# Both layer norms' scalings on GpSimd, and another table for the order of the side work

## The edit

The scalings of `xn` and `x2` (`normalise`, seven instructions each per image) go from VectorE to GpSimd, where they stand behind the roots. In GpSimd's order the first four of `x2` stand in unit 5, behind `layernorm2(c, 1)`, which waits for the statistics of projections 2 and 3. The table FILLS is another one: no two steps of `ps_a` stand next to each other within a unit (units 10 and 14 hold two with a step of `ps_c` between), `conv` 6 is no longer split, and most of q and k comes two to three units later. The last group's `divide` is spread over units 1 and 2, and the logarithm and exponential before it (`guess`) lie in different units. On VectorE `divide`, `weights` and `gelu` come behind a unit's side steps; before, they came ahead of them.

```diff
         FILLS = (
-            (("y", 0), ("conv", 4)), (("y", 1), ("xnT", 0), ("conv half", 5)), (("y", 2), ("conv", 5), ("y", 3)),
-            (("proj", 0), ("xnT", 1), ("conv half", 6)), (("proj", 1), ("conv", 6)), (("proj", 2), ("v", 0), ("proj", 3)),
-            (("v", 1), ("x2T", 0)), (("xnT", 2), ("x2T", 1), ("xnT", 3)), (("logits", 0), ("qk", 0)),
-            (("lT", 0), ("qk", 1), ("x2T", 2)), (("x2T", 3), ("qk", 2)), (("logits", 1), ("qk", 3)),
-            (("lT", 1), ("qk", 4)), (("qk", 5),), (("v", 2), ("cT", 0), ("v", 3)), (("disp", 0), ("conv half", 0)),
-            (("xt", 0), ("conv", 0)), (("xt", 1), ("conv half", 1)), (("hidden", 0), ("conv", 1)),
-            (("cT", 1), ("conv", 2)), (("conv", 3), ("yt", 0)))
-        A_FROM, C_FROM = 15, 3
+            (("y", 0), ("conv", 3)), (("y", 1), ("conv", 4)), (("y", 2), ("xnT", 0), ("y", 3)),
+            (("proj", 0), ("conv half", 5)), (("conv", 5), ("proj", 1)), (("proj", 2), ("xnT", 1), ("proj", 3)),
+            (("x2T", 0), ("conv", 6)), (("x2T", 1), ("v", 0)), (("logits", 0), ("v", 1)),
+            (("lT", 0), ("xnT", 2), ("x2T", 2)), (("xnT", 3), ("x2T", 3), ("qk", 0)), (("logits", 1), ("qk", 1)),
+            (("lT", 1), ("qk", 2)), (("v", 2),), (("v", 3), ("cT", 0), ("qk", 3)), (("disp", 0), ("qk", 4)),
+            (("xt", 0), ("qk", 5)), (("xt", 1), ("conv half", 0)), (("hidden", 0), ("conv", 0)),
+            (("cT", 1), ("conv", 1)), (("conv", 2), ("yt", 0)))
+        A_FROM, C_FROM = 17, 3
...
+            GUESS = ((6, 8), (15, 16), (20, 0))
+            GUESSED = lambda i, u: i if u >= NT - 1 else i - 1
...
-            NORM1 = (0, AT["conv", 6] + 1)
             NORM2 = (AT["proj", 1] + 1, AT["proj", 3] + 2)
-            WEIGHTS, GELU = AT["lT", 1] + 2, AT["hidden", 0] + 1
+            WEIGHTS, GELU = AT["disp", 0] - 1, AT["hidden", 0] + 1
+            DIVIDE = {9: (0, 0, 1), 10: (0, 2), 17: (1, 0, 1), 18: (1, 2), 1: (2, 0, 1), 2: (2, 2, 3)}
...
-                    if u % NT == 1 and live(b):
-                        for part in range(4 if g == NG - 1 else 3):
-                            divide(b, g, part)
-                    if u == WEIGHTS and live(i - 1):
-                        weights(i - 1)
-                    if u == GELU and live(i - 1):
-                        gelu(i - 1, 1)
-                        gelu(i - 1, 2)
-                    for part in range(2):
-                        if u == NORM2[part] and live(i - 1):
-                            factor2(i - 1, part)
-                            normalise(x2, h2, mv2, sc2[:, 1], part, "x2_ready")
-                        if u == NORM1[part] and live(i + 1):
-                            dve.wait_ge(sem["ln1_pool"], upto("ln1_pool", i + 1, 2 * part + 2))
-                            normalise(xn, h[:, (i + 1) % 3], mv, rstd, part, "xn_ready")
...
+                    for part in range(2):
+                        if u == NORM2[part] and live(i - 1):
+                            factor2(i - 1, part)
+                    if u in DIVIDE and live(i if u >= NT else i - 1):
+                        for part in DIVIDE[u][1:]:
+                            divide(i if u >= NT else i - 1, DIVIDE[u][0], part)
+                    if u == WEIGHTS and live(i - 1):
+                        weights(i - 1)
+                    if u == GELU and live(i - 1):
+                        gelu(i - 1, 1)
+                        gelu(i - 1, 2)
...
+            def normalise(dst, src, agg, factor, part, ready):
+                for tile in groups[part]:
+                    last = G_.tensor_scalar(dst[:, tile], src[:, tile], agg[:, tile, 0:1], factor[:, tile:tile + 1],
+                                            ALU.subtract, ALU.mult)
+                last.then_inc(sem[ready], 1)
...
+                pool.wait_ge(sem["ln1_pool"], upto("ln1_pool", a, 2 * part + 2))
+                pool.wait_ge(sem["a_filled"], upto("a_filled", a - 1, a_nth["xnT", 2 * part + 1]))
+                normalise(xn, h[:, a % 3], mv, rstd, part, "xn_ready")
...
+            def scale2(c, part):
+                pool.wait_ge(sem["ln2_chain"], upto("ln2_chain", c, 4 * part + 4))
+                pool.wait_ge(sem["c_filled"], upto("c_filled", c - 1, c_nth["xt", 1]))
+                normalise(x2, h2, mv2, sc2[:, 1], part, "x2_ready")
...
                         if u == AT["proj", 2 * part + 1] and live(c_image(i, u)):
                             layernorm2(c_image(i, u), part)
+                    if u == AT["proj", 1] + 1 and live(i - 1):
+                        scale2(i - 1, 0)
+                    if u == AT["proj", 3] + 2 and live(i - 1):
+                        scale2(i - 1, 1)
```

More of the change, by code:

```diff
@@ L52 @@
     o_copied=6, o_bcast=6, o_guess=6, o_chain=7, o_ready=3,
-    c_filled=23, c_drained=23, c_chain=23, stats2_done=4, ln2_chain=10, ln2_pool=6, x2_ready=2,
+    c_filled=23, c_drained=23, c_chain=23, stats2_done=4, ln2_aggregated=2, ln2_chain=8, ln2_pool=6, x2_ready=2,
     disp_exp=1, combine_ready=1, comb_exp=1, diag_ready=1,
@@ L621, in step @@
                     following = (i, u + 1) if u + 1 < UNITS else (i + 1, 0)
-                    b, g = (i, u // NT - 1) if u >= NT else (i - 1, NG - 1)
                     for pair in range(2):
@@ L625, in step @@
                             exps(*following, pair)
-                        if u % NT == 0 and live(b):
-                            guess(b, g, pair)
+                    if u == AT["lT", 1] + 2 and live(i - 1):
+                        act.wait_ge(sem["c_chain"], upto("c_chain", i - 1, 2))
+                        nc.scalar.activation(lT[:, 0:N], lT[:, 0:N], ACT.Exp, bias=nmax[:], accum_out=dsum[:])\
+                            .then_inc(sem["disp_exp"], 1)
                     for kind, k in FILLS[u]:
@@ L636, in step @@
                         nc.scalar.activation(lc[:], lc[:], ACT.Exp).then_inc(sem["comb_exp"], 1)
[L637 to L641, removed]
+                    for g in range(NG):
+                        for part in range(2):
+                            if u == GUESS[g][part] and live(GUESSED(i, u)):
+                                guess(GUESSED(i, u), g, part)
             act.preload_act_table_set("natural_log_exp_and_others")
@@ L781, in factor2 @@
                     .then_inc(sem["ln2_chain"], 1)
-                dve.wait_ge(sem["ln2_chain"], upto("ln2_chain", c, 5 * part + 2))
+                dve.wait_ge(sem["ln2_chain"], upto("ln2_chain", c, 4 * part + 1))
                 V.tensor_scalar(sc2[:, 0, span], sc2[:, 0, span], L2_EPS, None, ALU.add).then_inc(sem["ln2_chain"], 1)
-                dve.wait_ge(sem["ln2_chain"], upto("ln2_chain", c, 5 * part + 3))
+                dve.wait_ge(sem["ln2_chain"], upto("ln2_chain", c, 4 * part + 2))
                 V.reciprocal(sc2[:, 0, span], sc2[:, 0, span]).then_inc(sem["ln2_chain"], 1)
-                dve.wait_ge(sem["ln2_chain"], upto("ln2_chain", c, 5 * part + 4))
+                dve.wait_ge(sem["ln2_chain"], upto("ln2_chain", c, 4 * part + 3))
                 V.tensor_tensor(sc2[:, 1, span], sc2[:, 0, span], pow2[:, 0, span], ALU.mult)\
                     .then_inc(sem["ln2_chain"], 1)
[L789 to L795, removed]
             def maxima(a):
@@ L959, in after_fill @@
                     if k % 2:
-                        combine(st2, mv2, "stats2_done", k + 1, "ln2_chain", c, k // 2)
+                        combine(st2, mv2, "stats2_done", k + 1, "ln2_aggregated", c, k // 2)
                 elif fill == ("logits", 1):
@@ L1002, in step @@
                             finish(c_image(i, u), fill)
+                    for fill in FILLS[u]:
                         after_fill(i, u, fill)
@@ L1027, in layernorm1 @@
                 G_.tensor_tensor(rstd[:, span], ve[:, span], const[0:TL, 0, span], ALU.pow).then_inc(sem["ln1_pool"], 1)
+                pool.wait_ge(sem["ln1_pool"], upto("ln1_pool", a, 2 * part + 2))
+                pool.wait_ge(sem["a_filled"], upto("a_filled", a - 1, a_nth["xnT", 2 * part + 1]))
+                normalise(xn, h[:, a % 3], mv, rstd, part, "xn_ready")
             def layernorm2(c, part):
                 span = slice(groups[part][0], groups[part][-1] + 1)
-                pool.wait_ge(sem["ln2_chain"], upto("ln2_chain", c, 5 * part + 1))
+                pool.wait_ge(sem["ln2_aggregated"], upto("ln2_aggregated", c, part + 1))
                 G_.tensor_tensor(ve2[:, 0, span], mv2[:, span, 1], const[0:TL, 3, span], ALU.add)\
```

## What the kernel has to compute

```python
h = tok(x, w, b, cls, pos)                 # 16x16 patches, stride 8: 730 tokens of 192
h = concatenate([h, txt], axis=1)          # + 77 text tokens: 807 tokens
h = h + attn(layernorm(h), ...)            # 12 heads of 16, softmax, output projection
h = h + ffn(layernorm(h), ...)             # l2-normalised tokens, logits against 32 slots,
                                           # softmax over tokens and over slots, gelu expert
def layernorm(x): return (x - mean(x)) / sqrt(var(x) + 1e-5)
```

## Baseline

| | before |
|---|---|
| time, three runs | 3855.12 us (3854.08 to 3856.32) |
| the profiled execution, its span | 3855.03 us, 3853.2 us |
| busy: TensorE, VectorE, ScalarE, GpSimd | 93%, 46%, 63%, 5% |
| chain that ended last: TensorE, VectorE, ScalarE, GpSimd | 76%, 12%, 7%, 2% |
| mean granted TensorE clock | 0.952 |

### Profiler output for the unedited kernel

The page is one execution under the profiler, slowest core; times in us unless marked ns, Lnnn a source line. Parts: engine busy times, 40 slices in busy tenths (PEclk is TensorE's granted clock), DMA queues, the critical chain, the costliest instruction groups (busy, mean ns, idle before and its releaser), DMA issues.

```text
span 3853.2 us, 64223 instructions
## 1 busy us (share of the span) xinstructions
PE 3568.7 (93%) x25800; PEld 1967.8 (51%) x25800; DVE 1784.9 (46%) x5315; ACT 2434.1 (63%) x3297; POOL 190.2 (5%) x325
## 2 busy tenths in 40 slices
PE   4999999999999999999999999999999999999985
PEld 3455555555555555555555555555555555555544
DVE  3344545454445454445454444454444444444443
ACT  0766666666667666667666666666666666676671
POOL 0000000000000000000000000000000000000000
PEclk8999999999999999999999999999999999999986
DMA  3332323232323242323232323232323332323210
GB/s 83 84 78 55 76 59 78 72 84 54 76 59 78 72 85 54 76 59 78 72 76 63 76 59 78 72 72 59 83 55 83 72 69 62 77 62 83 59 33 14
DMA packets 115303, 264.13 MB, mean 69 GB/s; under 512 B 24234, under 2 KB 53208, under 8 KB 114996
## 3 DMA queue, kind: packets, MB, share of 16 engines
q1 hardware_dynamic: 114996, 259.94, 30.2%
HBM read 160.53 MB, written 99.26 MB: 67 GB/s over the span
## 4 chain that ended last, share of the span: by engine, by line
PE 76%; DVE 12%; ACT 7%; issue 2%; POOL 2%; DMA 0%; SPq 0%; DVEq 0%; ACTq 0%
PE ps_o L508 21%; PE ps_s L492 16%; PE ps_a L411 8%; PE ps_a L388 5%; ACT probs L589 5%; PE ps_c L430 3%; PE ps_a L418 3%; PE ps_a L394 3%; PE ps_c L443 3%; PE ps_c L463 2%; PE ps_a L390 2%; PE ps_c L476 2%; PE ps_a L392 2%; POOL pow L1037 1%; PE ps_c L453 1%
## 5 line engine op out<-in xcount | busy, mean ns | idle before, releaser
L589 ACT ACTIVATE probs<-ps_s 115x808 f32<-115x808 f32 (+1 forms) x2688 | 2113.4, 842 | 1077.9 <-PE ps_s L492 1074.6
L508 PE MATMUL ps_o<-probs,v 115*17 115x404 f32 (+1 forms) x10752 | 1089.3, 524 | 1.1 <-ACT probs L589 1.1
L492 PE MATMUL ps_s<-Qs,Ks 48*115 48x404 f32 (+1 forms) x5376 | 896.8, 405 | 35.7 <-ACT probs L589 34.2
L492 PEld LDWEIGHTS ps_s<-Qs,Ks 48*115 48x115 f32 (+1 forms) x5376 | 405.4, 179 | 767.5 <-ACT probs L589 538.1
L508 PEld LDWEIGHTS ps_o<-probs,v 115*17 115x17 f32 (+1 forms) x10752 | 251.4, 98 | 512.3 <-issue 510.9
L388 PE MATMUL ps_a<-w_conv_sb,xa_sb 128*108 128x192 f32 (+1 forms) x896 | 218.8, 371 | 144.1 <-DVE xnT L710 110.7
L411 PE MATMUL ps_a<-xnT,w_qk_sb 96*128 96x404 f32 x768 | 322.3, 545 | 7.5 <-DVE parts L716 6.9
L716 DVE SCALAR_TENSOR_TENSOR parts<-ps_a,b_qk_sb,parts 128x404 fp32r<-128x404 f32 x192 | 122.7, 639 | 330.5 <-ACT parts L606 330.5
L606 ACT ACTIVATE parts<-ps_a,b_qk_sb 128x404 fp32r<-128x404 f32 x192 | 114.7, 598 | 249.6 <-PE ps_a L411 246.6
L388 PEld LDWEIGHTS ps_a<-w_conv_sb,xa_sb 128*108 128x108 f32 (+1 forms) x896 | 142.8, 184 | 181.1 <-DVE xnT L710 125.5
L430 PE MATMUL ps_c<-w_p_sb,oT 128*117 128x192 f32 x896 | 182.7, 345 | 36.3 <-DVE h L868 35.8
(11 more groups left out here) (123 smaller groups left out, 3500.2 us busy)
## 6 DMA issues: line engine op xcount, KB each, us to landing
scr_parts<-parts SPq DMA_DIRECT2D x96, 808.0 KB, 3.3
Qs<-scr_parts SPq DMA_DIRECT2D x576, 101.0 KB, 3.8
Ks<-scr_parts SPq DMA_DIRECT2D x576, 101.0 KB, 5.0
xa_sb<-in_x SPq DMA_DIRECT2D x32, 756.0 KB, 4.7
out<-y SPq DMA_DIRECT2D x32, 486.0 KB
xb_sb<-in_x SPq DMA_DIRECT2D x64, 189.0 KB, 5.2
out<-y SPq DMA_DIRECT2D x32, 60.8 KB
h<-in_txt SPq DMA_DIRECT2D x32, 31.5 KB
```

The costliest lines, as they stand in the source:

```text
L492: last = mm(ps_s[0:m, hf, r, 0:HF], Ks[64 * r:64 * r + kr, buf, pair, TS * tile:TS * tile + m], Qs[64 * r:64 * r + kr, buf, pair, hf * HF: ...
L508: last = mm(ps_o[32 * j:32 * j + HD + 1, hf, 0:HF], v[0:m, b % 2, tile, 4 * g + j], probs[0:m, (b + unit) % 2, j, hf * HF:hf * HF + HF], s ...
L589: nc.scalar.activation(probs[0:m, (b + unit) % 2, 2 * pair:2 * pair + 2, hf * HF:hf * HF + HF], ps_s[0:m, hf, :, 0:HF], ACT.Exp).then_inc( ...
```

## A guess before measuring

TensorE was taken to bound the kernel, through its idle time and clock. Old waits of 4.7 us less 2.5 us of new waiting gave about 2.2 us an image, 70 us in all: 3785 us; predicted 3780, range 3660 to 3860 us.

## On the chip

New time over old: 1.0166, so slower.

| | before | after |
|---|---|---|
| time, first set | 3854.6 us (3853.32 to 3856.32) | 3969.11 us (3919.76 to 4106.09), four executions |
| time, second set, another chip | 3856.77 us (3854.8 to 3860.94) | 3920.81 us (3913.46 to 3950.95), four executions |
| ratio, first and second set | | 1.0166 [1.0103, 1.0230] and 1.0179 [1.0128, 1.0229] |

The change made the kernel slower by 1.7 to 1.8%. The first set's ratio counts a fifth execution besides the four, of 3898.67 us, the shortest of all. The first trace is of the longest execution; the second trace (3927.85 us) is the one to compare with before.

The account below looks back on a forecast made before the run.

Parts of the forecast that it names:

- The waits that go: TensorE's waits for `xnT` before the convolution's next half and `h` before projection 3 go, together 4.7 us an image.
- The place of the new wait: TensorE waits at the transpose of `x2`, whose first four tiles GpSimd scales only behind its roots for projections 2 and 3.
- Its size: GpSimd estimated at 0.4 to 0.6 us a tile, 1.6 to 2.4 us for four; TensorE waits some 2.5 us an image.
- The clock: TensorE's clock keeps falling once an image, behind the new wait; if it stays up, 3 us an image more, about 3690 us.
- The sum as a whole: TensorE's waits: 4.7 less 2.5, about 2.2 us an image, 70 us in 32 images, giving 3785 us.
- The way to the other side: GpSimd takes 1.2 us a tile of `x2`, wait 5.5 us, about 3880 us; slower by over 0.2%: chance 0.13.

## Looking back

### Why the prediction was wrong

The main cause of the slowdown is that GpSimd scales the first four tiles of `x2` too late, at 1.00 us a tile, while TensorE stands: 160 us in 32 images, more than the new table won. They stand behind GpSimd's roots for projections 2 and 3 and behind factors that VectorE makes only after the unit's side steps. With VectorE's factors and GpSimd's four scalings both put ahead, still on GpSimd and as slow, the wait was 8.8 us and the kernel took 3752.5 us instead of 3920.8, 2.8% less than before. A second loss lies on top, in the clock: in the best images the changed kernel takes 116.0 to 116.1 us, as before (116.1), and the images above that have stretches at the lower clock without a wait ahead.

- **The waits that go: right.** The prediction took 4.7 us an image of waiting away, for `xnT` and for `h`. The wait for `xnT` before the convolution fell from 110.7 us to 1.5, that for `h` from 35.8 to 10.3 us, together 4.2 us an image. With the new table alone and all scalings on VectorE, TensorE's idle time fell by 73.6 us and the kernel took 3814 us. The prediction gave the gain in the wait for `h` to the scalings' leaving VectorE; in that kernel they had not left, and the wait was 10.2 us.
- **The place of the new wait: right. Its size: wrong by a factor of two, and this is the step that failed.** The prediction put the wait in unit 6, before the transpose of `x2`, and estimated 0.4 to 0.6 us a tile on GpSimd and 2.5 us of wait an image. It had the start nearly right: the tiles began 0.8 us after TensorE asked. But a tile of 117x192 took 1.00 us, four took 3.98, and the wait was 4.9. VectorE's 0.31 us a tile told nothing about the other engine, and the rows of GpSimd were all of 3 to 8 elements a partition. The missing 2.5 us are 80 us in 32 images, enough to turn 70 us of gain into a small loss. The Trainium skill bears on it in two places: "GPSIMD Engine Reference", at its head, calls VectorE roughly two times as fast for ordinary elementwise work, and its section "Engine selection" says that GpSimd with one input is roughly line-rate. The traces do not agree: 1.00 us against 0.31, a factor of 3.2, for one tensor input with two scalars a partition.
- **The clock: wrong in kind.** The prediction expected one slow stretch an image, behind the new wait, as before. That one is there. But the first images of one trace of the change, and all between 1200 and 2400 us in the other, also had stretches of up to 24 us at the lower level without any wait ahead, among the 32-column matmuls of units 14 to 16. TensorE's busy time, for the same matmuls, rose by 23 us in the one trace and 218 us in the other. The sum put this at nothing.
- **The sum as a whole would have failed even with the wait it assumed.** With two of the four tiles on VectorE the wait was 3.0 us an image, near the assumed 2.5. The kernel took 3889 us, not 3785, and was still 1.1% slower than before: TensorE was idle only 12.9 us less than before, not 70, and busy 24.1 us more. The wait was 17 us longer than assumed, the old waits gave 16 us less than the 4.7 us an image, and the remaining 24 us of idle time are not traced to single waits.
- **The way to the other side was the nearest to what happened.** It said 1.2 us a tile, a wait of 5.5 us and 3880 us, and it was given a chance of 0.13, with the range ending at 3860 us, though no row priced GpSimd at this width.

What stays open is what starts the slow stretches without a wait. They weigh differently in kernels with the same table: TensorE's busy time is 13.0 us below before with `x2` first in GpSimd's order and 65.8 us above it with `x2` back on VectorE. The first of these took 4008.8 us, at a mean clock of 0.880, in one of its four executions. How much time a shorter wait saves is open too: with two of the tiles on VectorE the waits fell by 63 us and the median by 32, within the spread of both kernels. The order of the small matmuls in units 14 to 16 was not tried by itself.

### What to carry to other kernels

Before work goes to another engine, look at what stands ahead of it, in that engine's order and in that of the engine which makes its inputs: the same four scalings at the same speed cost 160 us of waiting in one order, and 9 us when they and their factors came earlier (the scalings by 4.7 us, measured from the start of projection 3). If no row prices an operation on the new engine at its real width, the range must hold a factor of three. In this kernel work with slack could go to the slower engine (where `xn` was scaled made no measured difference), and 4 us of work that TensorE asked for about when it began could not. Where TensorE is busy over 90% of the time, split every difference into idle and busy time: the same matmuls with more busy time are a slower clock, and a gain in waits can vanish there.

### What the runs showed of the hardware

- GpSimd takes 1.00 us for `(x - mean) * factor` over 117x192 in float32, with hardly any spread (1002 to 1012 ns over 147 instructions of one trace); VectorE takes 0.375 us alone and 0.31 back to back.
- Waits of 2.2 us before, 4.9 us after and 3.0 us with the tiles shared each went with 3.4 or 6.8 us at the lower clock in nearly every image, beginning within the wait or right behind it; waits of 1.4 us before the convolution and 0.9 us before projection 3 in an image of the kernel before did not.
- The slow clock also comes while TensorE is busy throughout, in stretches up to 24 us long. In the trace of the change with 3926.0 us they were there until 1040 us and then gone until the last images, in the same program with the same steps.
- The time from image to image comes out alike in different kernels: 116.1 us in the mean before, 116.0 to 116.1 us in 22 intervals of the change, and in ten with the tiles shared, though their waits for `x2` are none, 4.9 and 3.0 us an image. Part of a gain in waits can be given back in clock: with `x2` back on VectorE TensorE was idle 80.9 us less than before and busy 65.8 us more.
